# Loads and stores rearranged, part of the first norm on GpSimd, two copies on ScalarE, and new instruction orders, in an attention and mixture-of-experts kernel

**Profiler page.** The page is one execution under the profiler, slowest core; times in us unless marked ns, Lnnn a source line. Parts: engine busy times, 40 slices in busy tenths (PEclk is TensorE's granted clock), DMA queues, the critical chain, the costliest instruction groups (busy, mean ns, idle before and its releaser), DMA issues.

```text
span 144.2 us, 2919 instructions
## 1 busy us (share of the span) xinstructions
PE 128.8 (89%) x863; PEld 102.1 (71%) x863; DVE 97.0 (67%) x436; ACT 70.0 (49%) x147; POOL 79.0 (55%) x110
## 2 busy tenths in 40 slices
PE   6999999999999999899999999999997999996000
PEld 2465666898867767879999997989997956565000
DVE  5134738678867997499579785771178574689970
ACT  3057355472366527573974535225553443217460
POOL 6400008402377887733776277487777777777440
PEclk9999999999999999999999999999999999999855
DMA  3999999999111111116543566658753294211136
GB/s 77 336 339 298 370 418 432 413 427 411 53 40 42 55 55 36 61 54 201 140 135 111 156 210 179 192 151 237 204 148 103 79 238 118 64 49 42 36 104 189
DMA packets 24560, 25.24 MB, mean 175 GB/s; under 512 B 2272, under 2 KB 21600, under 8 KB 23520
## 3 DMA queue, kind: packets, MB, share of 16 engines
q1 hardware_dynamic: 15056, 17.11, 35.3%
q0 software_dynamic: 2048, 4.20, 10.2%
q10 hardware_dynamic: 7440, 3.75, 8.8%
HBM read 9.91 MB, written 15.14 MB: 174 GB/s over the span
## 4 chain that ended last, share of the span: by engine, by line
PE 43%; POOL 19%; DVE 12%; issue 9%; DMA 7%; SPq 3%; DVEq 2%; ACT 0%; POOLq 0%
PE ps_s L1632 12%; POOL xs_scratch L391 10%; POOL y_back L402 7%; PE ps_z L1655 6%; PE ps_s L1526 6%; DMA x_in<-xs_scratch 4%; PE ps_z L1564 4%; PE ps_m L1661 3%; PE ps_t L1602 2%; PE ps_t L1541 2%; DVE w_in L1043 2%; PE ps_m L1497 2%; DMA y_back<-ys_scratch,rows_y 2%; POOL rstd L366 2%; SPq L321 2%
## 5 line engine op out<-in xcount | busy, mean ns | idle before, releaser
L391 POOL DMA_INDIRECT xs_scratch<-x,slots x32 | 31.5, 985 | 12.5 <-issue 9.1
L402 POOL DMA_INDIRECT y_back<-ys_scratch,rows_y x32 | 30.8, 964 | 11.1 <-issue 10.8
L366 POOL TENSOR_TENSOR rstd<-ve,minus_half 128x1 f32<-128x1 f32 (+1 forms) x13 | 7.9, 611 | 32.5 <-DVE ve L765 32.4
L1026 DVE TENSOR_TENSOR h<-silu,ps_s 128x512 f32<-128x512 f32 (+1 forms) x22 | 14.6, 663 | 11.9 <-PE ps_s L1632 5.6
L533 ACT ACTIVATE silu<-ps_s 128x512 f32<-128x512 f32 (+1 forms) x22 | 12.8, 584 | 16.1 <-PE ps_s L1625 9.6
L1564 PEld LDWEIGHTS ps_z<-v,pT 128*128 128x128 f32 x144 | 17.5, 192 | 3.5 <-issue 2.3
L1564 PE MATMUL ps_z<-v,pT 128*128 128x128 f32 x144 | 19.4, 280 | 0.2 <-issue 0.2
L1526 PE MATMUL ps_s<-kT,qT 128*128 128x512 f32 (+3 forms) x48 | 18.2, 492 | 0.0
L719 DVE TENSOR_REDUCE negmax<-ps_s 128x1 f32<-128x128 f32 (+7 forms) x16 | 12.0, 751 | 7.0 <-PE ps_s L1528 7.0
L499 ACT ACTIVATE probs<-ps_s,negmax 128x128 f32<-128x128 f32 (+7 forms) x16 | 11.9, 742 | 7.3 <-DVE negmax L719 7.0
L540 ACT COPY y_out<-ps_z 128x512 f32<-128x512 f32 (+1 forms) x14 | 7.9, 563 | 15.1 <-PE ps_z L1655 15.1
(11 more groups left out here) (146 smaller groups left out, 226.7 us busy)
## 6 DMA issues: line engine op xcount, KB each, us to landing
xs_scratch<-y_back SPq DMA_DIRECT2D x2, 4160.0 KB, 19.8
ys_scratch<-y_out ACTq DMA_DIRECT2D x11, 256.0 KB, 2.9
x_in<-xs_scratch SPq DMA_DIRECT2D x29, 64.0 KB, 2.0
x_in<-xs_scratch SPq DMA_DIRECT2D x6, 256.0 KB, 3.1
out_dram<-xs SPq DMA_DIRECT2D x3, 256.0 KB, 2.4
ys_scratch<-y_out ACTq DMA_DIRECT2D x3, 192.0 KB, 2.1
xT<-in_xT_dram SPq DMA_DIRECT2D x2, 256.0 KB, 4.3
xT<-in_xT_dram SPq DMA_DIRECT2D x1, 512.0 KB, 8.3
```

What stands on the lines that cost most here:

```text
L391: nc.gpsimd.indirect_dma_start(xs_dram[f // 2], bass.IndirectOffsetOnAxis(slots[:, f, k, t:t + 1], 0), x1[:, CT * f + t, :], None).then_in ...
L402: nc.gpsimd.indirect_dma_start(y_back[:, f, t, k, :], None, ys_dram[u], bass.IndirectOffsetOnAxis(rows_y[:, k, f, t:t + 1], 0)).then_inc(g ...
L1026: nc.vector.tensor_tensor(h[:, h_place(j), 0:w], silu[:, j % 2, 0:w], ps_s[:, j % 2, C:C + w], ALU.mult).then_inc(h_ready, 1)
```

**Timings so far.**

| what | value |
|---|---|
| time, median of 3 runs | 145.23 us (145.2 to 145.75) |
| time of the profiled execution | 145.89 us |
| its span | 144.2 us |
| PE busy | 128.8 us, 89% |
| DVE busy | 97.0 us, 67% |
| POOL busy | 79.0 us, 55% |
| ACT busy | 70.0 us, 49% |
| 32 scatters on POOL (L391), busy | 31.5 us, idle before them 12.5 us |
| 32 gathers on POOL (L402), busy | 30.8 us, idle before them 11.1 us |

**Computes.**

```python
# x: 2 sequences x 1024 tokens x 128, fp32
Q, K, V = x @ Wq.T + bq, x @ Wk.T + bk, x @ Wv.T + bv
Z = softmax(where(causal, Q @ K.T / sqrt(128), -inf)) @ V
x = layernorm(x + Z)                       # the first norm
scores = softmax(x @ gate_w.T)             # 8 experts
idx = top_k(scores + gate_bias, 2)
y = 0
for e in range(8):
    gate_e = sum(where(idx == e, scores[idx], 0))
    y += gate_e * ((silu(x @ w1[e].T) * (x @ w3[e].T)) @ w2[e].T)
z = (silu(x @ sw1.T) * (x @ sw3.T)) @ sw2.T      # 2 shared experts
out = layernorm(x + y + z)                 # the second norm
```

**Modification.**

- Loads: `watt` comes in two transfers (the key and query weights, then the value weights); `cols` moves to SyncE's queue; the second load of `xT` is issued only once the first has landed; `xs` comes in two halves.
- The scale of the queries goes from a VectorE operation on the weights to the `scale` operand of ScalarE's copy out of PSUM. The warm-up has 8 matmuls for 11.
- GpSimd applies the first norm of tiles 1 to 5 (`norm1_by_pool`).
- ScalarE for VectorE copies the first group of the transposed probabilities of tiles 6 and 7.
- The two output stores whose data ScalarE makes are issued from ScalarE's queue.
- The program orders of the four engines are set anew; shown are the parts around routing.

```diff
-    WARM = 11
+    WARM = 8
+    BY_POOL = [1, 2, 3, 4, 5]
-    BY_DVE = [(0, 0), (4, 0), (6, 0), (7, 0)]
+    BY_DVE = [(0, 0), (4, 0)]
...
             sp.dma_start(xT[:, 0:C], xT_in[:, 0:C]).then_inc(ld_xT[0], 16)
+            sp.dma_start(cols[:, :], cols_in).then_inc(ld_cols, 16)
+
+            sp.wait_ge(ld_xT[0], 16)
             sp.dma_start(xT[:, C:S], xT_in[:, C:S]).then_inc(ld_xT[1], 16)
-            sp.dma_start(xs[:, :, :], x.rearrange("b (t p) d -> p (b t) d", p=P)).then_inc(ld_x, 16)
+            sp.dma_start(xs[:, 0:ST, :], x[0].rearrange("(t p) d -> p t d", p=P)).then_inc(ld_x[0], 16)
             sp.dma_start(xT[:, S:2 * S], xT_in[:, S:2 * S]).then_inc(ld_xT[2], 16)
+            sp.dma_start(xs[:, ST:NT, :], x[1].rearrange("(t p) d -> p t d", p=P)).then_inc(ld_x[1], 16)
...
-            store(0, by_act=True)
-            store(1, by_act=True)
             store(0)
             store(1)
             store(2)
...
+            def norm1_by_pool(g):
+                pool.wait_ge(rstd1_ready, 1 + next(k for k, (t0, t1) in enumerate(FACTORS1) if g < t1))
+                t = ORDER[g]
+                nc.gpsimd.tensor_scalar(x1[:, t, :], y1[:, t, :], mv1[:, t, 0:1], rstd1[:, t:t + 1],
+                                        ALU.subtract, ALU.mult).then_inc(x1_by_pool, 1)
...
             rstd1_tiles(0)
             xs_with_bv(2)
+            rstd1_tiles(1)
+            norm1_by_pool(1)
+            rstd1_tiles(2)
+            norm1_by_pool(2)
+            rstd1_tiles(3)
+            norm1_by_pool(3)
             xs_with_bv(3)
-            rstd1_tiles(1)
-            rstd1_tiles(2)
-            rstd1_tiles(3)
             rstd1_tiles(4)
             rstd1_tiles(5)
+            norm1_by_pool(4)
+            norm1_by_pool(5)
             rstd1_tiles(6)
+            scatter(0, 0)
             rstd1_tiles(7)
-            scatter(0, 0)
             scatter(0, 1)
...
-            act.dma_start(watt[:, :], w_att).then_inc(ld_watt, 16)
-            act.dma_start(cols[:, :], cols_in).then_inc(ld_cols, 16)
+            act.dma_start(watt[:, 0:2 * P], w_att[:, 0:2 * P]).then_inc(ld_watt, 16)
+            act.dma_start(watt[:, 2 * P:3 * P], w_att[:, 2 * P:3 * P]).then_inc(ld_wv, 16)
...
-                                            bias=bqk[:, 1 - q:2 - q])
+                                            bias=bqk[:, 1 - q:2 - q], scale=SCALE if q else 1.0)
...
+            def store_scaled(k):
+                act.wait_ge(o_by_act, k + 1)
+                t0, t1 = ACT_PARTS[k]
+                act.dma_start(out.rearrange("b (t p) d -> p (b t) d", p=P)[:, t0:t1, :], o[:, t0:t1, :]
+                              ).then_inc(stored, 16)
...
             scaled(0)
             scaled(1)
+            store_scaled(0)
+            store_scaled(1)
...
-            dve.wait_ge(ld_watt, 16)
-            nc.vector.tensor_scalar(watt[:, P:2 * P], watt[:, P:2 * P], SCALE, None, ALU.mult).then_inc(watt_ready, 1)
             dve.wait_ge(ld_cols, 16)
-            nc.vector.tensor_scalar(bqk[:, 0:1], bqk[:, 0:1], SCALE, None, ALU.mult).then_inc(watt_ready, 1)
+            nc.vector.tensor_scalar(bqk[:, 0:1], bqk[:, 0:1], SCALE, None, ALU.mult).then_inc(bq_ready, 1)
...
-            pe.wait_ge(watt_ready, 1)
+            pe.wait_ge(ld_watt, 16)
             pe.wait_ge(ld_xT[0], 16)
             project(0, 0, ps_s[:, 0, 0:C]).then_inc(kq_made, 1)
             project(0, 1, ps_s[:, 0, C:2 * C]).then_inc(kq_made, 1)
+            pe.wait_ge(ld_wv, 16)
             project(0, 4, ps_t[:, 0, :]).then_inc(v_made, 1)
             pe.wait_ge(consts_ready, 3)
             scores(0)
             scores(1)
-            project_later(0, 3)
             pe.wait_ge(ld_xT[1], 16)
             project(0, 2, ps_z[:, :]).then_inc(kq_made, 1)
...
             transpose_x_in(1)
             up(1)
+            transpose_x_in(2)
             transpose_x1(3)
-            transpose_x_in(2)
             down(1)
             logits(3)
             up(2)
+            transpose_x_in(3)
             up(3)
-            transpose_x_in(3)
             transpose_x_in(4)
             down(2)
+            ranks(3)
             up(4)
-            ranks(3)
+            transpose_x_in(5)
             down(3)
-            transpose_x_in(5)
             up(5)
```

More of the change, by code:

```diff
@@ L250, in attention_moe_block @@
         ld_xT = [sem(f"ld_xT{k}") for k in range(3)]
-        ld_watt, ld_cols, ld_rows, ld_x = sem("ld_watt"), sem("ld_cols"), sem("ld_rows"), sem("ld_x")
+        ld_watt, ld_wv, ld_cols, ld_rows = sem("ld_watt"), sem("ld_wv"), sem("ld_cols"), sem("ld_rows")
+        ld_x = [sem(f"ld_x{b}") for b in range(B)]
         xs_ready = sem("xs_ready")
@@ L592, in _ @@
             pT_out(4, 1)
+            v_later(1, 0)
             exp(6)
+            x1T_out(0)
             pT_out(5, 0)
             pT_out(5, 1)
-            v_later(1, 0)
+            router_exp(0)
             exp(7)
-            x1T_out(0)
+            pT_out(6, 0)
             pT_out(6, 1)
-            router_exp(0)
-            pT_out(7, 1)
             kq_later(1, 2)
             exp(8)
+            pT_out(7, 0)
+            pT_out(7, 1)
+            kq_later(1, 3)
             pT_out(8, 0)
-            kq_later(1, 3)
             exp(9)
@@ L633, in _ @@
             silu_step(1)
-            nc.scalar.activation(act_dummy[:, 2:3], warm[:, 0:1], ACT.Exp)
             x1T_out(3)
             xsT_out(2)
-            y_group_out(0)
+            nc.scalar.activation(act_dummy[:, 2:3], warm[:, 0:1], ACT.Exp)
             router_exp(3)
@@ L640, in _ @@
             silu_step(2)
+            y_group_out(0)
+            y_store(0)
             silu_step(3)
-            y_store(0)
             xsT_out(3)
@@ L697, in _ @@
             silu_step(21)
+            nc.scalar.activation(act_dummy[:, 4:5], warm[:, 0:1], ACT.Sqrt)
             centred(0)
-            nc.scalar.activation(act_dummy[:, 4:5], warm[:, 0:1], ACT.Sqrt)
+            centred(1)
             half_sd2_tiles(0)
-            centred(1)
             scaled(0)
             scaled(1)
+            store_scaled(0)
+            store_scaled(1)
         @block.vector
@@ L1232, in _ @@
             ahead_first(0)
-            norm1_mean(6)
             ahead_next(0, 2)
-            norm1_var(6)
-            norm1_apply(4)
-            norm1_rinv(8)
+            norm1_stats(5)
             ahead_next(0, 3)
             ahead_next(0, 4)
-            norm1_sum(7)
+            norm1_mean(5)
+            norm1_rinv(7)
             slots_no(0)
-            norm1_stats(7)
-            norm1_mean(7)
-            norm1_var(7)
             slots_picked(0)
             slots_sum(0)
+            norm1_sum(6)
+            norm1_var(5)
             row_max(9)
-            norm1_apply(5)
+            norm1_stats(6)
+            norm1_mean(6)
+            norm1_var(6)
+            norm1_apply(6)
+            norm1_sum(7)
+            norm1_stats(7)
             row_max(10)
-            norm1_apply(6)
+            norm1_mean(7)
+            norm1_rinv(8)
+            norm1_var(7)
             norm1_apply(7)
             gates_gated(0)
-            norm1_sum(8)
             row_max(11)
             norm1_rinv(9)
+            norm1_sum(8)
             norm1_stats(8)
             norm1_rinv(10)
+            norm1_mean(8)
             row_max(12)
@@ L1284, in _ @@
             slots_sum(1)
+            norm1_rinv(11)
             counts(0)
             row_max(13)
+            table_tiles(0)
+            norm1_sum(11)
             norm1_stats(10)
-            norm1_sum(11)
-            table_tiles(0)
+            table_upto(0)
             norm1_stats(11)
-            table_upto(0)
+            table_step(0)
             norm1_mean(10)
             norm1_mean(11)
+            norm1_var(9)
+            table_end(0)
+            norm1_rinv(12)
+            table_past(0)
@@ L1294, in _ @@
             norm1_apply(8)
-            norm1_var(9)
             norm1_apply(9)
-            row_max(14)
             norm1_apply(10)
             norm1_apply(11)
-            row_max(15)
[L1301 to L1306, removed]
+            norm1_rinv(13)
+            norm1_sum(12)
+            table_past_step(0)
+            table_back(0)
+            row_max(14)
+            table_e(0)
@@ L1307, in _ @@
+            row_max(15)
+            gates_gated(1)
+            table_expert(0)
             norm1_sum(13)
-            norm1_rinv(14)
-            norm1_stats(12)
-            norm1_mean(12)
             router_lmax(2)
             router_cent(2)
+            norm1_stats(12)
+            norm1_stats(13)
+            norm1_rinv(14)
+            norm1_mean(12)
+            norm1_mean(13)
             router_esum(2)
-            table_back(0)
-            skip_tiles(0)
+            norm1_var(10)
@@ L1344, in _ @@
-            norm1_apply(13)
             ahead_next(2, 4)
             norm1_sum(15)
-            norm1_apply(14)
+            norm1_apply(12)
+            norm1_apply(13)
+            rows_first(0)
```

(144 more changed lines are left out.)

209 lines of the change are left out of this document (93 added, 116 removed).

**Effect.** The edit cost 1.3% of the run time.

The changed kernel takes 147.68 us (median of 13 runs, 146.16 to 149.4) and the kernel before 145.27 us (13 runs, 144.97 to 145.97). The ratio is 1.0126 with a 95% interval of 1.01 to 1.0152: 1.3% slower. The changed kernel also scatters more: 3.2 us from its lowest to its highest run, where the kernel before has 1.0. Its profiled execution took 147.98 us, with a span of 146.2 us.

A forecast was written before the change was run, and what follows sets the result against it. TensorE, until unit 0's expert groups are through, and then GpSimd's back-to-back gathers were taken to share the bound. Terms: 0.6 - 0.2 + 0.4 + 0.9 = 1.7 us off 145.23, so 143.5 us, range 141.9 to 145.1.

The forecast's parts named there:

- the new order as a gain of 0.4 us: At the first gather: unit 0's last stores hang on a saturated TensorE, so the new order gives only some 0.4 us.
- the slots of chunk 3: Before the first gather: these slots, which held GpSimd for 3.43 us, were to come about 2 us earlier.
- the norm of tiles 1 to 3: Norm tiles on GpSimd help start chunk 0's scatters some 3 us earlier; chunk 1's wait for slots, so worth nothing alone.
- From the first gather on, GpSimd issues back to back.: From 93.73 to 134.01 us GpSimd issues 32 gathers back to back, so an earlier first gather brings the end forward.
- The tail gives 0.9 us.: At the end: two of SyncE's six stores (3.93 us) go to ScalarE's queue, about 0.9 us less.
- The start gives 0.6 us, less 0.1 to 0.3.: Before TensorE's first projection at 5.92: 0.6 us off; xT's held-back second part may give 0.1 to 0.3 back.
- The strongest way to slower.: Early attention: waiting on xT delays later loads some 4 us, TensorE stalls, 2.5 us lost: 146.2 us; slower overall 0.08.

**Why the prediction was wrong.**

**The outcome.** 143.5 us was forecast, with a range of 141.9 to 145.1, and 147.68 us was measured (ratio to before 1.0126, 1.01 to 1.0152). The main cause is the new program orders. With the changed loads, scale, GpSimd norm, ScalarE copies and stores in the old orders, the kernel took 145.32 us beside 145.57, a ratio of 0.9986 (0.9945 to 1.0026); the same with the new orders is the changed kernel. So the orders cost 1.4%, some 2.0 us. Both halves of them cost time: new orders behind attention alone gave 148.76 us beside 145.93 (1.0195, 1.0143 to 1.0247), and new orders up to its end alone 146.87 beside 145.57 (1.0089, 1.0038 to 1.014). What isn't shown is how the new orders would do without the changed loads and moves, which was not timed.

**The step that failed: the new order as a gain of 0.4 us, where it cost some 2.0.** The prediction took the orders as a small gain at the first gather, nothing behind it, and had the time turn on the loads and stores. In the trace the lead of TensorE shrank on the way to the first gather and didn't grow: 0.71 us at the end of attention, 0.64 at ScalarE's last copy of unit 0 (87.58 for 88.22), 0.50 at the first gather (93.23 for 93.73). Behind that, 2.5 us were lost up to the end. The prediction looked at what is moved forward (the slots of chunk 3, the norm of tiles 1 to 3) and not at what is thereby moved back. The slots of chunk 3 came 0.84 us earlier and not about 2 (first scatter at 81.33 for 82.17), and the first scatter of chunk 2, which had waited for no slots, came 1.49 us later (70.17 for 68.68). VectorE's order is a list in which one instruction with a long wait holds all behind it. The plainest case is seen in the traces of two kernels whose attention ends within 0.1 us of one another. In the one with the new order behind attention, the picking of weights (1.45 us of idle VectorE and 1.17 us of copies) stands ahead of the statistics of attention's last tile, TensorE waits 1.37 us for that tile, and the first gather comes 1.78 us later. The two differ in more than that, so what this step alone costs is not measured. In the changed kernel the copies stand ahead of the last sum onto the residual, at 65.01 us, and part of them falls before TensorE's last product with V has ended; the last tile's variance is ready 2.5 us after attention there, and 1.55 us in the kernel before.

The Trainium skill, page "PSUM — Partial Sum Buffer", section "Engine vs sequencer instructions", states that the queues of ScalarE, VectorE and GpSimd are strictly first in, first out. By that rule the tile behind the picked weights cannot pass them, and the trace agrees: the tile's sum was there at 65.45 us, VectorE stood idle for 1.45 us and copied, and the statistics started at 68.16.

**"From the first gather on, GpSimd issues back to back."** True before, and not after. The changed kernel has a hole of 2.19 us in front of chunk 3's gathers. TensorE's last routed product comes at 120.00 us for 117.14, 1.72 us of it from the shared step that now goes first, and the remaining 1.14 us are left from a wait of 1.60 us for row loads that were issued 2.4 us later. From that product to chunk 3's first gather the kernel before took 6.98 us (117.14 to 124.12) and the changed one 5.70 (120.00 to 125.70): some 1.3 us of room, for a product that came 2.86 us later. With only the last group put back ahead of the shared step, the hole shrank from 2.19 to 0.43 us, but the kernel still took 147.64 us (1.0171). With unit 2's table of tiles and the last steps put back too, the gathers ran without a hole, and the kernel took 147.45 us (1.0139). The same three steps, put back in the kernel that has new orders behind attention alone, gave 1.61 us (148.76 to 147.15), and put alone into the old orders they cost nothing that can be measured (0.9998). So the hole is real, but neither it nor the three steps together carry the 2.0 us, and no single step is shown to be the cause.

**"The tail gives 0.9 us."** Two of six stores moved to ScalarE's queue, and SyncE's four took 2.17 us where six had taken 3.93. But the new order also puts the square roots of tiles 0 to 7 behind a sum that waits for the last gather: ScalarE's eight scalings began at 139.95 and its last store at 142.42, the last of all. The end came 11.65 us after the last gather's issue, 0.51 later than before. With the old last steps put back it was 10.98, and 11.46 with the other two steps put back as well. In the old orders, too, the term was too large. SyncE's row of stores ended 0.70 us sooner after the last gather (8.22 for 8.92 us), but the end came only 0.27 us sooner (10.87 for 11.14), for a forecast of 0.9.

**"The start gives 0.6 us, less 0.1 to 0.3."** In the traces it gave more and kept it badly. TensorE's first projection came at 4.61 to 4.69 us in the changed kernel and in all variants but one (4.83), 1.1 to 1.3 earlier than 5.92. In the changed kernel 0.71 us of it was left at the end of attention (65.61 for 66.32). In the kernel with old orders 0.31 us was left, since its first four matmuls took 3.11 us, for 2.13 before. In another with nearly all old orders, whose first matmuls took 2.25 us, 1.17 us stayed up to the first gather (92.56 for 93.73). Start and tail together were forecast at 1.3 us; in the old orders all changes but the orders gave 0.2 us (0.9986), and at most 0.8 by the interval. So even without the orders' cost the forecast of 143.5 us would have been some 1.5 us too low.

**"The strongest way to slower."** The second load of xT, held back until the first has landed, was named for it with 146.2 us. That isn't what happened: TensorE waited 0.33 us for it, and the kernel with all changed loads in old orders lost nothing that can be measured.

**What stays open.** Why the changed kernel with the three steps put back has its first gather at 95.17 us and not 93.23 is not settled. ScalarE had copied out unit 0's last group within 0.16 us of the same time, so its store probably landed late, which no view shows. Each kernel has one trace, and the runs of the changed kernel spread over 3.2 us. The first matmuls alone make a difference of 1.1 us between traces (1.98 us in some, 3.11 or 3.20 in others), and it isn't known how often either came up in the runs without a trace; so the ends of two traces alone don't rank two kernels. How the 1.3% divides between the orders within attention and those behind it is known only in this sense: each half alone costs time, 0.9% and 2.0%, and together they cost less than the second, so they do not add.

**What to carry to other kernels.**

A change that re-sorts the program orders has to be read by what is moved back: for each engine, find the instructions with a long wait (a register load for a table, a sum that waits for a transfer) and ask what stands behind them now. To judge a bundle, time it once without its new orders; here that one kernel (0.9986) told more than three repairs read off one trace, of which each changed its row as forecast and none moved the time clear of noise in its few runs. Before two traces are compared by their ends, compare their first microseconds: 1.1 us of difference can stand there with nothing changed in them. A row with no wait is not a row with nothing to lose: the room before it (some 1.3 us at chunk 3's gathers, nothing at chunk 2's scatters) has to be read from its neighbours.

**What the runs showed of the hardware.**

The first four matmuls of the projections, 512 columns each, took 1.98 us in the changed kernel's trace and 3.11 us in the trace of the same loads in the old orders, with the same warm-up and start (4.62 and 4.64 us). Here are weight loads of the slow one, and then of the fast one:

```profile
5.66 0.34 PEld L1515 LDWEIGHTS ps_s<-xT,watt 128*128 128x128 f32 x1 [0.52 <-issue]
6.51 0.34 PEld L1515 LDWEIGHTS ps_s<-xT,watt 128*128 128x128 f32 x1 [0.52 <-issue]
```

```profile
5.16 0.19 PEld L1515 LDWEIGHTS ps_s<-xT,watt 128*128 128x128 f32 x1 [0.24 <-issue]
5.58 0.19 PEld L1515 LDWEIGHTS ps_s<-xT,watt 128*128 128x128 f32 x1 [0.24 <-issue]
6.01 0.19 PEld L1519 LDWEIGHTS ps_t<-watt,xT 128*128 128x128 f32 x1 [0.24 <-issue]
```

Those of the projections' last matmuls take 0.34 us and stand 0.85 us apart in the slow one, and 0.19 and 0.42 to 0.43 us in the fast one; 1.13 us is lost on the four matmuls. The granted clock in the rows is 1.00 for both stretches (full speed, 2.4 GHz), so the rows don't name the cause. The two kernels differ only in orders behind these matmuls, and the changed kernel with one late step put back showed both forms: 3.20 us with the last routed group put back, 1.99 us with the last steps. So it looks like a thing of the execution and not of the kernel; no kernel was traced twice.

The Trainium skill, page "TensorE: Matmul & The Clock Gate", "Part 1: The HAM clock gate", says that a cold array starts its matmuls twice as far apart as a warm one, and that the number of cold matmuls at the start differs between runs of one kernel. The factor of two agrees with 0.85 for 0.43 us; that the clock was low there is not shown by the rows of these runs.

The program makes the first gather wait until unit 0's stores have landed. In the changed kernel's trace the last of them, 192 KB, was issued at 88.1 us and took 4.3 us to land, and the gather came 0.8 us behind that. The stretch was not the same from trace to trace: from ScalarE's last copy of unit 0 to the first gather it took 5.65 us in the changed kernel's (87.58 to 93.23) and 7.43 us in that of the kernel with the three steps put back (87.74 to 95.17). The Trainium skill, page "DMA: Bandwidth & Descriptors", section "Why a DMA increments its semaphore by 16 and not by 1", says that a transfer's engines finish independently and that each counts the semaphore up by itself; the spread would fit one late engine, which no view of these traces shows.
